# A few matmuls of constants ahead of three normalisations in a four-layer fp32 kernel

**Profiler page.** How to read it: one execution, slowest core, us unless ns; L and a number is a source line. 1 busy time by engine, 2 the same in 40 slices (tenths; PEclk the granted TensorE clock), 3 DMA queues, 4 the chain that set the end, 5 groups by cost and what they waited for, 6 DMA issues and landing times. The chain is left out here.

```text
span 917.2 us, 22100 instructions
## 1 busy us (share of the span) xinstructions
PE 791.1 (86%) x6384; PEld 495.0 (54%) x6384; DVE 561.6 (61%) x1388; ACT 420.3 (46%) x1086; POOL 398.6 (43%) x405
## 2 busy tenths in 40 slices
PE   4889999999778969999992699999698969999992
PEld 4556666665544644444461577767564544444462
DVE  3355454555458447878827476676659447877835
ACT  2344444444231137777740355445232137777740
POOL 1023232232222347777720366556412347777730
PEclk9999999999989989999997899999969989999997
DMA  8500000000012919999104000000013919999106
GB/s 313 207 1 1 1 0 0 0 0 1 1 46 69 360 56 322 392 392 378 45 3 183 0 2 0 1 0 0 1 46 96 353 37 323 383 390 383 49 3 229
DMA packets 52929, 116.18 MB, mean 127 GB/s; under 512 B 9740, under 2 KB 14794, under 8 KB 52320
## 3 DMA queue, kind: packets, MB, share of 16 engines
q1 hardware_dynamic: 43808, 98.18, 29.1%
q0 software_dynamic: 9024, 16.82, 5.3%
HBM read 107.33 MB, written 15.47 MB: 134 GB/s over the span
## 5 line engine op out<-in xcount | busy, mean ns | idle before, releaser
L690 POOL TENSOR_TENSOR prob<-prob,rinv 128x512 f32<-128x512 f32 (+1 forms) x128 | 105.3, 826 | 188.8 <-DVE rinv L834 188.3
L1355 POOL DMA_INDIRECT y_rows<-y,dest x94 | 104.2, 1108 | 72.5 <-ACT y L1523 51.8
L1408 PE MATMUL banks<-w,xgT 128*32 x376 | 128.6, 465 | 2.6 <-DVE lane L1566 2.1
L1413 PE MATMUL banks<-lane,xgT 128*32 128x352 f32 x1128 | 130.1, 465 | 0.0
L630 ACT ACTIVATE prob<-S,nmax 128x128 f32<-128x128 f32 (+1 forms) x256 | 104.9, 418 | 53.1 <-DVE nmax L828 52.4
L459 PE MATMUL S<-kT,qT 128*128 (+2 forms) x512 | 120.0, 344 | 6.1 <-ACT qT L609 4.5
L958 POOL DMA_INDIRECT xg<-xn_rows,ids x94 | 107.2, 1140 | 40.3 <-issue 24.7
L1566 DVE COPY lane<-w 128x704 f32 x188 | 95.0, 545 | 20.0 <-issue 17.0
L843 DVE COPY probT<-T 128x512 f32<-128x512 f32 (+1 forms) x128 | 70.3, 550 | 47.0 <-PE T L479 46.6
L1444 PE MATMUL banks<-lane,hTs 128*32 128x256 f32 x1128 | 97.4, 380 | 0.0
L1439 PE MATMUL banks<-w,hTs 128*32 x376 | 96.2, 379 | 0.0
(11 more groups left out here) (188 smaller groups left out, 1430.4 us busy)
## 6 DMA issues: line engine op xcount, KB each, us to landing
w<-w_dram SPq DMA_DIRECT2D x120, 352.0 KB
w<-w_dram SPq DMA_DIRECT2D x120, 256.0 KB
w<-y_rows SPq DMA_DIRECT2D x16, 512.0 KB, 7.4
w_wq_nopeT<-wq_nopeT_dram SPq DMA_DIRECT2D x1, 2048.0 KB, 9.6
w_wo_a<-wo_a_dram SPq DMA_DIRECT2D x1, 2048.0 KB, 16.2
xn_rows<-xn SPq DMA_DIRECT2D x2, 1024.0 KB, 4.4
w_se_up<-se_up_dram SPq DMA_DIRECT2D x1, 1536.0 KB, 18.7
xg<-xn_rows,ids POOLq DMA_INDIRECT x94
```

What stands on the lines that cost most here:

```text
L690: pool.tensor_tensor(prob[:, p % 4, :, 0:w], prob[:, p % 4, :, 0:w], rinv[:, i, 2 * p:2 * p + 2].unsqueeze(2).broadcast_to([P, 2, w]), ALU ...
L1355: pool.indirect_dma_start(g["y_dram"], bass.IndirectOffsetOnAxis(ap=dest[:, k:k + 1].bitcast(U32), axis=0), y[:, k % YD, :], None, bounds_ ...
L1408: pe.matmul(G[p % 2][0:SLOT, s, 0:2 * INTER], xgT[:, p % 2, s, c, 0:SLOT], w13[:, bass.ds(at[k], 1), c, :].rearrange("p a n -> p (a n)"), ...
L1413: last = pe.matmul(G[p % 2][rows, s, 0:2 * INTER], xgT[:, p % 2, s, c, rows], lane13[:, k % LANE_DEPTH, lane - 1, c, :], start=(c == 0), s ...
```

**Starting point.**

| | us |
|---|---|
| runs of the kernel before | 917.48, 921.14, 922.47 |
| median | 921.14 |
| profiled execution, its own time | 919.07 |
| span in that profile | 917.2 |
| TensorE matmul busy | 791.1 (86% of the span), 6384 instructions |
| VectorE busy | 561.6 (61%) |
| ScalarE busy | 420.3 (46%) |
| GpSimd busy | 398.6 (43%) |
| mean granted TensorE clock | 0.958 of full speed |

**Task.**

```python
x = x + attn_a(layernorm(x))   # latent attention, 16 heads, causal, 4 x 256 tokens
x = x + ffn(layernorm(x))      # 60 experts of width 176, top 4 for each token, and a shared expert of width 704
x = x + attn_b(layernorm(x))   # rotary attention, 16 heads of 16, causal
x = x + ffn(layernorm(x))      # the same experts again

def ffn(x):
    shared = (silu(gu[:, :704]) * gu[:, 704:]) @ se_down.T * sigmoid(x @ shared_gate.T)   # gu = x @ se_up.T
    weights, sel = top_k(softmax(x @ gate_w.T), 4)
    sparse = sum_over_experts(cw_e * (silu(g_e) * u_e) @ w2_e.T)
    return shared + sparse
```

**Modification.** Three heads get matmuls of the identity with the first 384 columns of a table of constants. At the head of each of the two routings there are four, into bank 7, and at the head of the second attention there are three, into bank O. The bank is written again with start=True before anything reads it. They stand ahead of the transposes of the normalised tiles in TensorE's order. They wait only for the table, which was loaded during the first phase. The first attention has none.

```diff
+def keep_busy(pe, g, bank, n):
+
+    pe.wait_ge(g["loaded"]["count"], 16 * len(LATE))
+    for k in range(n):
+        pe.matmul(bank[:, 0:3 * P], g["ident"][:, :], g["count"][:, 0:3 * P], start=True, stop=True)
...
             def _(pe):
                 pe.sem_inc(summed, START)
                 pe.wait_ge(g["loaded_x"], 48)
+                if not latent:
+                    keep_busy(pe, g, O, 3)
                 norm.tensor(pe, g, [T[0], T[1], S[0], S[1]])
...
                     pe.wait_ge(g["loaded_x"], 48)
+                    keep_busy(pe, g, bank[7], 4)
                     norm.tensor(pe, g, bank[0:4])
                     pe.wait_ge(xnT_done, NT // 2)
```

**Predicted.** The prediction put transposes and gate matmuls on the path, slowed by TensorE's low clock after idle phase heads. Terms 2.4 + 3.3 + 0 made 5.7 us, trimmed to 5.3: 921.1 - 5.3 = 915.8 us, range 911.5 to 920.5.

**After the run.** Run time went down by 1.0%.

| | kernel before | with the change |
|---|---|---|
| runs | 20 | 20 |
| median, us | 918.5 | 908.64 |
| lowest to highest, us | 910.32 to 923.63 | 903.6 to 913.96 |
| profiled execution: span, us | 917.2 | 906.1 |
| mean granted TensorE clock in it | 0.958 | 0.975 |

The ratio is 0.9896, with a 95% interval of 0.9871 to 0.9921: the change makes the kernel about 1% faster, 9.9 us by the medians. The forecast was 915.8 us and a gain of 5.3 us. Part of the distance to 915.8 is the starting point: the three first runs of the kernel before had a median of 921.14 us, twenty have 918.5.

The account below looks back on a forecast made before the run.

Parts of the forecast that it names:

- what lies behind the gate: Behind the gate matmuls: logits, VectorE's routing chain and expert weights wait for them; the sum has no term for it.
- a head where the clock falls anyway: Any phase head: the clock may still fall despite added matmuls, so the 5.7 us sum is cut to 5.3 us.
- Transposes and copies end 1.2 us earlier in each routing: Routing heads: at full clock, transposes and copies end about 1.2 us earlier in each, 2.4 us together.
- The clock mostly holds, since four matmuls last 1.3 us: Routing heads: four matmuls last about 1.3 us, idle is at most 2.7 us at a time, so the clock mostly holds.
- The gate matmuls save 3.3 us in the second routing and nothing in the first: The 32 gate matmuls: the second routing's go from 7.08 to 3.79 us, saving 3.3; the first's already take 3.79.
- The second attention: 0: Second attention's head: clock long low, three matmuls don't raise it and end before the tiles arrive; gain 0, no cost.
- The clock falls later, the thin gate matmuls don't bring it back, and the kernel takes 924 us: Rival, routings: clock falls during transposes, first routing also pays 3.3 us, shared products run slow; 924 us, no separate chance.

**Why the gain was real and nearly twice the size forecast.**

The forecast was a gain of 5.3 us, from four terms: 2.4 us from earlier transposes and copies in the two routings, 3.3 us from the gate matmuls, nothing from what lies behind the gate, nothing from the second attention, less 0.4 us for a head where the clock falls anyway. Measured were 9.9 us.

**The main cause.** The added matmuls keep TensorE's granted clock at its upper level (2.4 GHz) through the head of each routing, where without them it falls to the lower (1.2 GHz) while TensorE waits for the normalised tiles. In the two profiles PEclk over the heads of the routings goes from 0.72 and 0.59 to 1.00 and 1.00. Matmuls of 8 columns in the same places left it at 0.72 and 0.58, and the kernel at 0.9963 and 0.9985 of before in two timings, against 0.9896 and 0.9883 with 384 columns. With the routings' matmuls alone the kernel took 0.9909 of before, with the second attention's alone 0.9965.

The runs say the same by their mean clocks alone. The time spent at the lower clock follows from a run's mean clock c and span s as 2 x (1 - c) x s, since there are two levels. Over 121 executions of all these kernels (those of before with them), it and the time have a correlation of 0.94, and a microsecond less at the lower clock goes with 0.34 us less of time. The kernel before spends 79 us at it on average (45 runs), the changed one 50 us (26 runs): 29 x 0.34 = 9.9 us, which is the difference of the medians. The agreement is in part built in, since the slope is fitted over these same kernels; among the 45 runs of the kernel before alone it is 0.40, which would make 11.6 us. Half-microsecond windows over the whole of both profiles show the lower level for 77.6 us before and for 45.2 us after. Of the 32.4 us between, 23.9 are the low stretches in the two routings' heads and gates (6.8 and 17.1 us). The Trainium skill ("TensorE: Matmul & The Clock Gate", Part 1) says that a gate on TensorE's clock is half open by default, that activity opens it fully, and that its two states are half and full rate. The traces agree on the two states: windows of half a microsecond show 0.50 and 1.00, and values between only where a window spans a change.

**Where the 9.9 us lie.** The steps of a routing are read from the timelines of seven traces. Four have no matmuls of 384 columns in their routings (the kernel before, the one with the second attention's alone, and two of the one with 8 columns), 8 routings in all; three have four in each (the full change twice, and the routings' matmuls alone), 6 routings. The last row is from the 4 routings of the full change alone, for a reason given below. Means in us:

| step of one routing | without | with four | gain |
|---|---|---|---|
| end of the last output projection to first gate matmul, second routing | 9.50 | 8.43 | 1.07 |
| the 32 gate matmuls | 5.16 | 3.78 | 1.38 |
| last gate matmul to the end of the lists | 52.27 | 51.19 | 1.08 |

The first routing's head gains 1.11 us by the same reading (first normalised tile to first gate matmul: 5.18 to 4.07 us). A routing so gains 3.5 us, and two gain 7.1 us. In the second attention the stretch from the first normalised tile to the first use of the projection is 6.8 us in four traces without the matmuls (6.1 to 7.5) and 5.9 us in three with three: 0.9 us. Together 8.0 us of the 9.9. The other 1.9 us are not placed: what follows a routing in its phase, the block of 94 expert steps, has the same code in all kernels and takes from 179.4 to 182.9 us in the eight profiles (from the last matmul of the shared expert's first product to the next normalisation or the end), which can hide a difference of that size.

**"Transposes and copies end 1.2 us earlier in each routing": right.** Measured 1.1 us in each. About a tenth of it comes with any added matmul: the transposes begin 0.79 us behind the start of the first normalised tile, also with 8 columns, and 0.88 us without.

**"The clock mostly holds, since four matmuls last 1.3 us": the conclusion held, the reason did not.** Four matmuls took 2.82 us at full clock, twice what was estimated from the columns. Two matmuls, which take 1.53 us, are what the forecast had in mind, and they kept the clock in only one of two profiled routings and gave 0.9967. With the work as the forecast sized it, the gain would have been about a third. That four matmuls were enough is luck as far as the forecast's reasoning goes.

**"The gate matmuls save 3.3 us in the second routing and nothing in the first": right in sum, wrong as a reading.** The forecast took one execution's short and long stretch for properties of the two routings. In 8 routings without the matmuls the gate took 3.8 us in four, 4.9 in one and 7.1 in three, the long form also in the first routing. The expected saving is 1.38 us in each, 2.8 us in both. In six routings with four matmuls it is 3.78 us every time.

**The term that was missing, and the step that failed: what lies behind the gate.** The forecast's sum ended at the gate and put what lies behind it at nothing, without a reason. Behind it 1.08 us are gained per routing, 2.2 us in both, the largest part of the miss that the traces place. Two places show it. In all four routings where the clock was low during the gate, 0.4 to 0.6 us more pass from the last gate matmul to the counting matmuls, and the matmuls of the lists take 21.0 us from the first to the last instead of 19.3 (a later low stretch lies in them). And the counting matmuls, which wait about 3 us for VectorE, sometimes meet a fallen clock. Here is the timeline of TensorE in the kernel before, the first routing and the second:

```profile
276.27 0.58 PE L1101 MATMUL banks<-chosen,tri_ones 128*128 128x480 bf16 x1 [3.06 <-DVE chosen L1188]
276.64 1.61 PE L1103 MATMUL banks<-chosen,tri_ones 128*128 128x420 bf16 x7
...
688.74 0.38 PE L1101 MATMUL banks<-chosen,tri_ones 128*128 128x480 bf16 x1 [1.39 <-DVE chosen L1188]
688.96 0.88 PE L1103 MATMUL banks<-chosen,tri_ones 128*128 128x420 bf16 x7
...
299.05 3.63 PE L1079 MATMUL banks<-xnT,w_se_up 128*128 128x512 f32 x8
...
710.17 5.08 PE L1079 MATMUL banks<-xnT,w_se_up 128*128 128x512 f32 x8
```

The seven counting matmuls take 1.61 us after a wait of 3.06 us, and 0.88 us after one of 1.39 us. The last two lines are shared products among the lists: 3.63 us in the first routing, 5.08 us in the second, where the clock fell once more. With the full change the wait for the counting is 3.04 to 3.06 us in both routings, and in both its profiles the clock held in the first routing (0.88 us) and fell in the second (1.61 us). From the gate to the end of the lists the first then took 50.4 us and the second 52.0; without the matmuls it was 51.9 where the gate was short and 52.6 where it was not. So a fall at the counting costs 1.5 us, and this part is a matter of when the clock falls. That it is won on average rests on 4 and 8 routings; why it is won in one routing and not in the other, no run settles.

The profile with the routings' matmuls alone is left out of this row. Its lists took 18.2 us twice, against 19.3 to 21.0 elsewhere, and with it the row would read 50.61 us and a gain of 1.66. In it the clock fell during or just behind the counting (the shared products behind took 8.81 and 8.33 us, against 7.11 where it held). Why its lists are shorter is not settled (GpSimd's products meet other steps of VectorE there, as the last section tells), and it is the fastest of its six executions.

**"The second attention: 0": too low by about 1 us.** The added matmuls ran there at the lower clock and cost something: three took 4.18 us, and the transposes began 0.6 us later behind the first normalised tile (1.48 instead of 0.88 us). But the low clock ended at about 505.8 us, 3.0 us behind the first normalised tile and during the transposes; in the profile before it ended at about 511.7 us, 6.4 us behind that tile and during the first projection. In two of the four traces without them it also ended early, and there the stretch took 6.1 us, only 0.2 us more than with them. So most of the 0.9 us is the earlier end of the low clock, which may be chance, and the figure rests on few executions.

**"The clock falls later, the thin gate matmuls don't bring it back, and the kernel takes 924 us": did not come.** With four matmuls in the head none of six gates was slow.

**Open.** Matmuls of 8 columns give a mean of 916.2 us against 918.7 before; their time at the lower clock (76 against 79 us) accounts for 1 us of that. The rest is 1.5 us by the means, about a sixth of the gain. Against the line through the 45 runs of before it is 1.4 us with a standard error of about 0.4, so the scatter of the executions alone hardly explains it. An effect of the added instructions themselves is left; the 0.1 us by which the transposes begin earlier in each head is a part of it, and the rest is not placed. Open is also why the clock falls in one execution and holds in another.

**What to carry to other kernels.**

Before a wait of a few microseconds on the critical path, give TensorE useless work that fills most of the wait and ends before the real work comes; in the routings here it ended 0.94 us before the tiles came, and the transposes and gate matmuls behind it ran at full clock in six of six. Where the clock is already low, the same work lasts longer: in the second attention it ran past the first tile and delayed the transposes by 0.6 us. Size the work from a row of the same form and type in the trace (an fp32 matmul was two instructions), and when in doubt fill the wait, since half of the work brought a third of the gain. When you price a low clock, don't stop at the first instructions and don't take one execution's stretch for the rule: look at several executions, compare their mean clocks and times, and follow the stage to its end.

**What the runs showed of the hardware that was not expected.**

The clock does not fall after a fixed idle time. Behind two matmuls and 2.23 us of idle time it held in one routing and fell in the other, there half a microsecond into the transposes; with 3.04 us it held in one routing and fell in the other of the same execution; with matmuls of 8 columns it fell in all four routings profiled, and not at the end of the 2.73 us of idle time behind them, but 0 to 1.5 us behind the last of them. How long it stays down varies too: about 7 us and about 17 us for the same code in the heads of the routings without matmuls, and in one execution 3.4 us, with another fall 3.4 us later. That second fall came in the middle of the gate matmuls, 2.4 us after the first of them, while TensorE had no pause. In three other routings these matmuls of 61 columns ran for 7.08 us without a pause at the lower clock, which came back 4.2 to 4.6 us into the shared expert's matmuls of 512 columns behind them.

VectorE's small comparison for the lists (L1262) takes 0.35 us alone and 1.44 us when GpSimd's product of 1.27 us has begun just before it, as the timeline of the profile after shows:

```profile
293.02 1.27 POOL L1065 TENSOR_TENSOR shT<-sg,up 128x512 f32<-128x512 f32 x1 [2.17 <-ACT up L1156]
293.06 1.44 DVE L1262 TENSOR_TENSOR in_step<-w_count,partf 128x188 f32<-128x188 f32 x1
...
295.60 0.35 DVE L1262 TENSOR_TENSOR in_step<-w_count,partf 128x188 f32<-128x188 f32 x1
```

In 14 of the 16 routings profiled it is the second of these comparisons that meets such a product. In the two of the kernel with the routings' matmuls alone, a product met the multiplication behind the first comparison, which took 1.61 us in place of 0.54, and the second comparison took 0.34 us. So the timing of the shared expert's work reaches VectorE's chain in this way. That TensorE's clock shifted it there is likely, since the shared expert's matmuls ran in part at the lower clock, but it is not shown.
